# One of eight source one-hots of the edge counts made by ScalarE in two steps

## What was changed

In each block of four pairs, the second source one-hot of the fourth pair is no longer made by VectorE's comparison. ScalarE makes it in two steps: the distance |source - iota| in 16-bit floats to a buffer of its own, then relu(1 - distance), which is 1 where the distance is 0 and 0 elsewhere. The distance is placed ahead of the copy of the block's first pair, the second step behind it. TensorE waits for the second step ahead of the fourth pair's products.

```diff
+        dist_src = at(12640, [128, HALF], f16)
...
+        s_ohs_act = sem("s_ohs_act")
...
                 pe.wait_ge(s_oh_ok, n + 1)
                 if n % WP == 0:
                     pe.wait_ge(s_oha_ok, n // WP + 1)
+                if n % WP == WP - 1:
+                    pe.wait_ge(s_ohs_act, 2 * (n // WP) + 2)
                 if n >= 3:
                     pe.wait_ge(s_cnt_left, n - 2)
...
+            def src_distance(n):
+                if n >= WP:
+                    act.wait_ge(s_cnt_ps, n - WP + 1)
+                A(dist_src, iota_src[:, 0:HALF], ACT.Abs, scale=-1.0, bias=srt_s[:, 2 * n + 1:2 * n + 2]).then_inc(s_ohs_act, 1)
+
+            def src_onehot(n):
+                act.wait_ge(s_ohs_act, 2 * (n // WP) + 1)
+                A(oh_src[:, 2 * (n % WP) + 1, 0:HALF], dist_src, ACT.Relu, scale=-1.0, bias=ones[:, 0:1]).then_inc(s_ohs_act, 1)
             for n in range(NPAIR):
+                if n % WP == 0:
+                    src_distance(n + WP - 1)
                 counts_out(n)
+                if n % WP == 0:
+                    src_onehot(n + WP - 1)
...
             def src_onehots(n):
                 if n >= WP:
                     dve.wait_ge(s_cnt_ps, n - WP + 1)
-                for e in range(2):
+                for e in range(1 if n % WP == WP - 1 else 2):
                     ins = v.tensor_scalar(oh_src[:, 2 * (n % WP) + e, 0:HALF], iota_src[:, 0:HALF],
                                           srt_s[:, 2 * n + e:2 * n + e + 1], None, ALU.is_equal)
                 ins.then_inc(s_oh_ok, 1)
```

## What the kernel has to compute

```python
edge_index = jnp.stack([src, dst])
x = _layernorm(x + _L0_gnn_ref(x, edge_index, ...))   # attention: segment_max, exp, segment_sum over dst
x = _layernorm(x + _L1_gnn_ref(x, edge_attr_4, edge_attr_8, edge_index, ...))
x = _layernorm(x + _L2_gnn_ref(x, ...))               # attention over row, spline layer
x = _layernorm(x + _L3_gnn_ref(x, ...))
# in _L3_gnn_ref
summed = jax.ops.segment_sum(x[src], dst, num_segments=x.shape[0])
deg = jax.ops.segment_sum(jnp.ones_like(dst, dtype=x.dtype), dst, num_segments=x.shape[0])
```

## Baseline

| | |
|---|---|
| time, median of 3 | 1709.79 us (1708.56 to 1710.83) |
| profiled execution | 1714.57 us, span 1712.7 us |
| mean granted TensorE clock | 0.945 of full |
| TensorE busy | 1464.3 us (85%) |
| VectorE busy | 1320.2 us (77%) |
| ScalarE busy | 723.2 us (42%) |
| GpSimd busy | 497.9 us (29%) |
| counting stage, 146 to 274 us | TensorE 117.3, VectorE 120.7, ScalarE 73.9, GpSimd 105.1 us busy of 128 |

### One profiled run, no edit

One profiled execution on the slowest core, in us unless ns is written; L12 is line 12 of the kernel. 1 busy time (PEld: TensorE's weight loads), 2 busy tenths in 40 slices (PEclk: granted clock), 3 DMA queues, 4 the chain that ended last, 5 costly groups with the idle time before them and its releaser, 6 DMA issues.

```text
span 1712.7 us, 23982 instructions
## 1 busy us (share of the span) xinstructions
PE 1464.3 (85%) x7759; PEld 790.3 (46%) x7759; DVE 1320.2 (77%) x2039; ACT 723.2 (42%) x1553; POOL 497.9 (29%) x490
## 2 busy tenths in 40 slices
PE   2878998257888784799999999859999999999997
PEld 2465445113333333665555555835544444444443
DVE  8795999997999998499999999779377646632232
ACT  1385654157555554455555555432244433412000
POOL 1788888800010002255565665000000000002000
PEclk9998997688999996899999999979999999999999
DMA  4101000134120201455565667001002111220000
GB/s 148 36 6 9 6 6 6 35 124 120 47 74 30 73 16 58 127 165 170 173 184 168 187 181 162 1 1 46 28 25 73 49 49 49 73 73 0 12 19 30
DMA packets 66683, 121.69 MB, mean 71 GB/s; under 512 B 12613, under 2 KB 31159, under 8 KB 66498
## 3 DMA queue, kind: packets, MB, share of 16 engines
q0 software_dynamic: 22944, 58.12, 13.7%
q1 hardware_dynamic: 42236, 58.82, 10.7%
q10 hardware_dynamic: 1446, 4.03, 0.7%
HBM read 105.52 MB, written 15.22 MB: 70 GB/s over the span
## 4 chain that ended last, share of the span: by engine, by line
PE 56%; DVE 21%; issue 9%; ACT 7%; DMA 4%; DVEq 2%; another core or an unknown queue 1%; SPq 0%; ACTq 0%; POOL 0%; POOLq 0%
PE PS L1187 18%; PE PS L1074 7%; DVE arena L1856 6%; PE PS L1157 5%; PE PS L1253 5%; PE PS L1060 4%; DVE arena L1852 3%; DVE arena L1820 3%; PE PS L863 2%; PE PS L777 2%; DMA x_sb<-in_x 2%; PE PS L1238 2%; PE PS L1249 2%; ACT arena L1298 2%; ACT arena L1513 2%
## 5 line engine op out<-in xcount | busy, mean ns | idle before, releaser
L1187 PE MATMUL PS<-arena 128*125 128x512 f32 x640 | 275.0, 592 | 0.0
L655 POOL DMA_INDIRECT recs<-arena x170 | 246.7, 1451 | 89.9 <-issue 89.6
L1513 ACT ACTIVATE arena<-arena,gslot 128x32 f32<-128x32 f32 x832 | 185.7, 308 | 174.6 <-PE PS L1074 98.4
L1074 PE MATMUL PS<-arena 128*32 128x128 f32 (+1 forms) x3328 | 233.4, 309 | 22.4 <-issue 10.2
L702 POOL DMA_INDIRECT arena<-xup,gidx x208 | 197.8, 951 | 145.5 <-DVE arena L1984 67.6
L1074 PEld LDWEIGHTS PS<-arena 128*32 128x32 f32 x3328 | 175.8, 110 | 132.7 <-issue 80.6
L991 PE MATMUL PS<-arena 125*128 125x512 f32 (+1 forms) x480 | 190.2, 534 | 44.4 <-DVE arena L1856 44.4
L1984 DVE TENSOR_TENSOR arena<-PS,arena 128x768 f32<-128x768 f32 x208 | 197.4, 949 | 0.0
L1187 PEld LDWEIGHTS PS<-arena 128*125 128x125 f32 x640 | 120.2, 188 | 154.5 <-issue 154.0
L991 PEld LDWEIGHTS PS<-arena 125*128 125x128 f32 x480 | 85.7, 191 | 148.9 <-issue 77.9
L709 POOL CAST arena<-cnt_s 125x1250 f32<-125x1250 uint16 x10 | 12.6, 1304 | 477.6 <-PE PS L1187 477.6
(11 more groups left out here) (318 smaller groups left out, 2110.7 us busy)
## 6 DMA issues: line engine op xcount, KB each, us to landing
arena<-in_spline_wT SPq DMA_DIRECT2D x16, 1024.0 KB, 5.3
arena<-uv_rows SPq DMA_DIRECT2D x14, 610.4 KB
arena<-h_rows SPq DMA_DIRECT2D x26, 256.0 KB
h_rows<-arena SPq DMA_DIRECT2D x24, 256.0 KB, 3.2
arena<-xup,gidx POOLq DMA_INDIRECT x208
recs<-arena POOLq DMA_INDIRECT x170
xup<-arena SPq DMA_DIRECT2D x10, 250.0 KB
out<-x_sb SPq DMA_DIRECT2D x10, 250.0 KB
```

The lines of the kernel that those rows point to most:

```text
L655: pool.indirect_dma_start(out=recs, out_offset=bass.IndirectOffsetOnAxis(pos[:, c:c + 1], 0), in_=rec[:, c, :], in_offset=None).then_inc(s ...
L1074: ins = t.matmul(PS[quad * DB:(quad + 1) * DB, bank, o0 * MUL:o0 * MUL + w], sel4[:, s, v * DB:(v + 1) * DB], prod[:, s, c0 * MUL:c1 * MUL ...
L1187: return t.matmul(PS[:NP, y2_bank(half, b), :], lhs[:, (k * HB + b) * NP:(k * HB + b + 1) * NP], w[:, k * D:(k + 1) * D], start=(first and ...
L1513: ins = A(sel4[:, s, y * DB:(y + 1) * DB], eq4[:, m // 4, s * DB:(s + 1) * DB], ACT.Copy, scale=gslot[:, par, c + R_Y + y:c + R_Y + y + 1])
```

## Expected

VectorE was taken to bound the counting stage: 9.0 us saved, less 4.2 for late copies and 1.0 for skip copies, near 4 us net. Forecast 1706.0 us, range 1701 to 1711.5.

## Timing with the edit

Run time stayed within half a per cent, up by 0.45%.

The kernel with the change takes 1718.49 us (median of 9 runs, 1715.96 to 1724.02) against 1710.75 us before (10 runs beside them); the ratio is 1.0045, 95% interval 1.0031 to 1.0059. The change makes the kernel slower by about 7.7 us.

The account below looks back on a forecast made before the run.

Parts of the forecast that it names:

- VectorE bounds the stage, ScalarE is about half idle.: Counting stage: VectorE works almost back to back; ScalarE idles 57 us, so 52 added passes of about 37 us fit.
- 26 fewer one-hots make 9.0 us, all on the path.: VectorE in the counting stage: each source one-hot removed saves 0.35 us, 26 save 9.0 us, all on the path.
- The second step, between the copies of pairs 4w and 4w+1, makes the flush of pair 4w+1 wait 0.1 to 0.3 us.: Counting stage: ScalarE's step delays the copy VectorE's flush needs, say 0.2 us in most blocks, 4 to 5 us in all.
- Five blocks with a skip copy cost another 1 us.: Counting stage: about five blocks also have a 0.59 us skip copy in that gap, another 1 us in all.
- The strongest way to the other side: a ScalarE pass of 0.9 us or more.: Each block would wait 0.5 us, more than the 0.35 saved; kernel about 1714 us; chance of slower overall 0.17.
- The later stages passed the loss on: After the counting stage: later stages go on from VectorE's last flush and pass on the net gain, near 4 us.

## Afterwards

### Why the prediction was wrong

The main cause: in a block of four pairs, VectorE adds up the counts of the second pair (pair 4w+1; the flush) only two pairs of work after it made that pair's one-hots, and the path between them (TensorE's products, ScalarE's copy, the hand-over) already took as long as that work. The removed one-hot shortened VectorE's side of this race and gained nothing; the second step, put ahead of the copy, lengthened the other side. Shown both ways: with the one-hot left out altogether (part of the counts is then missing) and no ScalarE step, the kernel took 0.9994 of the time before (0.9982 to 1.0005) and the counting stage 128.05 us against 128.06; with the steps in place and VectorE still making all eight it took 1.0040 (1.0024 to 1.0056) and the stage 136.5 us. And with nothing but the flush moved one pair later, the changed kernel came back from 1.0045 to 0.9992 (0.9978 to 1.0005).

Two words for what follows: a one-hot pair normally takes 0.67 us on VectorE, and "slow pair" means one of over 0.8 us; the undisturbed block is the block of four pairs without a slow pair or a skip copy, 4.51 us before.

Point by point:

- "VectorE bounds the stage, ScalarE is about half idle." True of the busy times (ScalarE idles 54 of the 128 us, not 57, and the two passes a block took 42.4 us in all, not 37; in throughput they fit all the same, 107.9 us of 135.9). But that VectorE did not wait did not mean that it was free to go faster: the flush of pair 4w+1 started 0.04 us after the earliest moment at which its copy allowed it, and in 24 of 26 blocks at most 0.08 us after it. The prediction never worked out that slack for the kernel before. This is the step that failed: it took VectorE's own work for the only limit of the block.
- "26 fewer one-hots make 9.0 us, all on the path." This term was wrong twice over. The group's busy time by count gives 0.35 us each, but two one-hots in a row overlap: a pair takes 0.59 us, a lone one 0.41, so the removal is worth at most 0.18 us a block, 4.7 us in all. And it wasn't on the path: removed alone it bought 0.0 us of stage.
- "The second step, between the copies of pairs 4w and 4w+1, makes the flush of pair 4w+1 wait 0.1 to 0.3 us." The mechanism and the place were right, the size was not: 0.47 us. The forecast had the copy's end at 196.4 to 196.6 and put the flush right there. From a copy's end to the start of a flush that waits for it there are 0.30 us (in the trace after, copy until 201.44, flush at 201.74). This hand-over can be read in the trace before too, where VectorE had to wait:

```profile
272.83 0.70 ACT L1354 ACTIVATE arena<-PS 125x626 uint16<-125x626 f32 x1
...
273.82 0.48 DVE L1775 TENSOR_TENSOR cnt_d<-arena,cnt_d 125x626 uint16 x1 [0.59 <-ACT arena L1354]
```

  273.82 - 273.53 = 0.29 us. Two smaller errors nearly cancel. The one-hot saves 0.18 and not 0.35, so that VectorE wants the copy later; and the block that the forecast read, 4.70 us long, holds a slow pair, which put its flush 0.19 us late (2.19 us behind the start of the copy of pair 4w, where the undisturbed block had 201.18 - 199.18 = 2.00):

```profile
193.93 0.87 DVE L1765 TENSOR_SCALAR arena<-iota_src,srt_s 128x626 bf16<-128x626 f16 x2
```

  The missing hand-over alone turns the sign: in the forecast's own terms, 0.2 + 0.3 = 0.5 us of wait stand against 0.35 saved. From the start of the fourth pair's one-hots to that flush 0.59 us passed before (200.59 to 201.18), and 0.85 now, behind a lone one-hot (200.89 to 201.74). These 0.26 us are nearly all of the 0.28 by which the undisturbed block grew, from 4.51 to 4.79, and 24 such blocks are 6.7 us.
- "Five blocks with a skip copy cost another 1 us." Right in kind: those blocks last 5.28 us, 0.49 over the ordinary one, 2.4 us in all. Before, single blocks were stretched as well, by 10 slow pairs; there are 21 now, but most of their time falls into the waits. The sum over the stage is 7.8 us.
- "The strongest way to the other side: a ScalarE pass of 0.9 us or more." A pass took 0.81 or 0.82 us and the next copy began 0.70 us after its start, as forecast, and the kernel was slower all the same. The condition named was the wrong one. By the Trainium skill, page "ScalarE: Activation LUTs", section "What ACT_TABLE_LOAD costs", an activation with a bias from memory takes about 280 ns and 0.833 ns an element, an estimate of 0.80 us for 626; the trace has 0.813 to 0.819 us and agrees.
- The later stages passed the loss on, as forecast: 7.8 us of stage in the traces, about 7.7 us of kernel in the medians (5.3 to 10.1 by the interval of the ratio).

What stands behind the main cause is a second limit that the prediction did not see at all. GpSimd's scatters and VectorE's one-hots disturb each other. With the flush a pair later and the scatters at work the changed kernel's stage took 130.7 us, with the scatters held back 120.0, on the same VectorE instructions, in one profiled execution each. The Trainium skill, page "SBUF — State Buffer", section "SBUF: two separate sides", has VectorE's faster modes and GpSimd take turns at one pair of ports, whoever starts first for its whole instruction. The traces agree that they get in each other's way, but a one-hot pair mostly grew by 0.19 us, not by the length of a 1.2 us scatter; that the ports are the cause, no run here shows.

Left open: why the kernel with the second step moved one copy later meets so many more slow one-hots (stage 133.8 us) than the one without steps (128.05), with one VectorE instruction fewer. In part VectorE pays where the scatter could have: of the pairs and lone one-hots that began 0.4 to 1.0 us after a scatter's start, 36 of 49 were stretched there, and 18 of 36 without steps. No run had the moved step without scatters. Nor was the later flush tried without the change, so how much of its gain it owes to the late copy alone stays open.

### What to carry to other kernels

An engine that never waits can still have no room to go faster: before taking work from it, compute for each of its waits how long ago the thing waited for was ready, counting the hand-over after the producer's end, here 0.30 us. Work moved to a half-idle engine goes where the next result of that engine isn't due; or give the consumer another step of lead first. And price a removed instruction by the distance between starts, not by its duration or the group's mean.

### What the runs showed of the hardware

- A one-hot pair (16-bit, SBUF to SBUF) and GpSimd's indirect DMA stretch each other: a slow pair mostly takes 0.86 us instead of 0.67, and every one began 0.4 to 1.0 us after the scatter's start; there is none once the scatters are held back. In that window one of the two is nearly always stretched. In the trace before, of 38 such pairs 10 were slow beside scatters of 1.2 or 1.3 us, 27 were not slow and their scatters took 1.6 or 1.7 us, and one was neither.
- From the end of a ScalarE copy to the start of the VectorE flush that waits for it 0.29 or 0.30 us pass in 22 of 25 such waits of the trace after (201.44 to 201.74 after, 273.53 to 273.82 before).
- Two instructions in a row on VectorE overlap in the profile: a one-hot takes 0.38 us alone and two take 0.67, so the second begins about 0.29 us after the first, and 0.41 us pass from a lone one-hot to a flush.
